# A relational graph transformer on one core: silu on ScalarE, weighted residuals ahead of time, and statistics instructions for the normalisations

**Profiler page.** The page is one execution under the profiler, slowest core; times in us unless marked ns, Lnnn a source line. Parts: engine busy times, 40 slices in busy tenths (PEclk is TensorE's granted clock), DMA queues, the critical chain, the costliest instruction groups (busy, mean ns, idle before and its releaser), DMA issues.

```text
span 2725.1 us, 44605 instructions
## 1 busy us (share of the span) xinstructions
PE 1718.2 (63%) x9046; PEld 1404.3 (52%) x9046; DVE 1645.0 (60%) x3881; ACT 966.1 (35%) x1628; POOL 1843.0 (68%) x1910
## 2 busy tenths in 40 slices
PE   1663367666766676666477376767667666667564
PEld 0331356555655565656344265656556556556353
DVE  5322376766666666767456377666666666766464
ACT  0331243333334333433255243433333343333231
POOL 5666777777777777776434777777777777777342
PEclk9986677766776776677689677666677776767655
DMA  5854788887878787887244688888888887887310
GB/s 120 222 161 129 222 249 248 249 235 230 251 231 243 225 256 230 243 237 214 62 164 195 198 252 256 236 238 252 238 234 251 246 236 235 255 236 226 99 24 12
DMA packets 635408, 568.37 MB, mean 209 GB/s; under 512 B 105589, under 2 KB 561981, under 8 KB 628806
## 3 DMA queue, kind: packets, MB, share of 16 engines
q0 software_dynamic: 92896, 268.20, 33.2%
q1 hardware_dynamic: 258008, 152.27, 19.9%
q10 hardware_dynamic: 284250, 145.56, 18.5%
HBM read 391.49 MB, written 190.83 MB: 214 GB/s over the span
## 4 chain that ended last, share of the span: by engine, by line
PE 39%; ACTq 18%; issue 16%; ACT 9%; SPq 5%; POOL 5%; DVE 4%; DMA 4%; POOLq 0%; DVEq 0%
PE ps L1035 19%; ACTq L1240 8%; PE ps L989 7%; ACTq L1241 7%; ACT small L1229 4%; ACT small L1271 3%; ACTq L1276 3%; PE ps L890 2%; PE ps L1020 2%; SPq L607 2%; SPq L608 2%; PE ps L1021 2%; PE ps L1010 2%; PE ps L870 1%; POOL x_slots L685 1%
## 5 line engine op out<-in xcount | busy, mean ns | idle before, releaser
L753 POOL DMA_INDIRECT big<-line_table,slot_idx x1568 | 1505.3, 960 | 505.0 <-issue 464.4
L1035 PE MATMUL ps<-big 128*128 128x136 f32 x3136 | 656.5, 391 | 6.8 <-DVE big L1705 3.3
L1035 PEld LDWEIGHTS ps<-big 128*128 128x128 f32 x3136 | 623.9, 293 | 51.3 <-issue 50.0
L989 PE MATMUL ps<-big,small 128*128 128x128 f32 x3136 | 538.7, 325 | 99.7 <-DMA big<-q_table 67.9
L989 PEld LDWEIGHTS ps<-big,small 128*128 128x128 f32 x3136 | 464.8, 228 | 116.3 <-issue 79.6
L1229 ACT ACTIVATE small<-small,part_minus 128x1024 f32<-128x1024 bf16 x196 | 223.5, 1140 | 701.6 <-issue 657.4
L1705 DVE TENSOR_TENSOR big<-big,ps 128x512 f32<-128x512 f32 x392 | 243.1, 682 | 284.4 <-ACT small L1253 279.2
L1271 ACT ACTIVATE small<-ps 128x408 f32<-128x408 f32 x588 | 266.0, 471 | 373.3 <-PE ps L1035 370.1
L1010 PE MATMUL ps<-ident,small 128*128 128x128 f32 x98 | 46.2, 472 | 523.7 <-ACT small L1246 494.0
L1659 DVE TENSOR_TENSOR big<-big,ps 128x512 f32<-128x512 f32 x392 | 265.0, 676 | 77.7 <-PE ps L989 63.6
L1010 PEld LDWEIGHTS ps<-ident,small 128*128 128x128 f32 x98 | 17.7, 181 | 542.4 <-ACT small L1246 511.5
(11 more groups left out here) (238 smaller groups left out, 1770.5 us busy)
## 6 DMA issues: line engine op xcount, KB each, us to landing
row_table<-small ACTq DMA_DIRECT2D x196, 408.0 KB
big<-q_table SPq DMA_DIRECT2D x1078, 64.0 KB
small<-rel_rows SPq DMA_DIRECT2D x98, 512.0 KB
big<-q_table ACTq DMA_DIRECT2D x490, 64.0 KB
row_table<-small ACTq DMA_DIRECT2D x98, 272.0 KB
big<-line_table,slot_idx POOLq DMA_INDIRECT x1568
small<-reset_rows SPq DMA_DIRECT2D x196, 64.0 KB
small<-row_table SPq DMA_DIRECT2D x196, 8.5 KB
```

Source lines behind the costliest of these rows:

```text
L753: pool.indirect_dma_start(out=lines[:, e.b, t, :], out_offset=None, in_=line_table, in_offset=bass.IndirectOffsetOnAxis(ap=slot_idx[e.b][: ...
L989: mm = pe.matmul(bank(j % 2, P, t % QT * P, (t % QT + 1) * P), spread[:, t, :], window[e.u][:, t, :], start=True, stop=True)
L1035: mm = pe.matmul(bank(2 + (UNITS * e.r + unit) % BANKS, P, at, at + SUMS), hot[e.u][:, t, :], lines[:, e.b, t, AT_SUMS:LINE], start=True, ...
```

**Timings so far.**

| | before |
|---|---|
| median of 3 runs | 2718.8 us |
| the profiled execution, its own time | 2726.9 us |
| its span | 2725.1 us |
| PE busy | 1718.2 us (63%) |
| DVE busy | 1645.0 us (60%) |
| ACT busy | 966.1 us (35%) |
| POOL busy | 1843.0 us (68%) |
| node and output stage between the edge stages, about | 1330 to 1516 us |
| head stage, about | 2572 us to the end |
| granted TensorE clock, 1366 to 1516 us | 0.92 of full speed |
| granted TensorE clock, 2600 to 2680 us | 0.54 of full speed |
| DVE's wait for PE in the first turn of the edge stage of layer 0 | 10.90 us |

**Reference program.**

```python
def gt_layer(x, src, dst, ntype, etype, Wk, Wq, Wv, Wa, pri, Watt, Wmsg, skip, g, b):
    k, q, v = (typed_linear(x, ntype, W).reshape(n, H, HS) for W in (Wk, Wq, Wv))
    kw = rel_apply(k[src], etype, Watt)
    a = (kw * q[dst]).sum(-1) * pri[:, etype].T / SQRT_D
    ex = jnp.exp(a - segment_max(a, dst)[dst])
    alpha = ex / (segment_sum(ex, dst)[dst] + 1e-16)
    m = rel_apply(v[src], etype, Wmsg)
    agg = segment_sum(alpha[..., None] * m, dst)
    out = jax.nn.silu(typed_linear(agg.reshape(n, HID), ntype, Wa))
    al = jax.nn.sigmoid(skip[ntype])[:, None]
    out = out * al + x * (1.0 - al)
    mu = out.mean(-1, keepdims=True)
    var = ((out - mu) ** 2).mean(-1, keepdims=True)
    return (out - mu) / jnp.sqrt(var + EPS) * g + b
...
emb = x
for l in range(2):
    emb = gt_layer(emb, ...)
return layernorm(x + emb @ Wff + bff)
```

**Change tried.**

- ACT computes `Silu` in place of `Sigmoid`, so that DVE's product of the gate and the linear result (`gated`) is gone; the linear result's bank is free as soon as ACT has read it.
- The product of the residual with `1 - alpha` is made for all 32 tiles by DVE at the start of each edge stage (`residuals_weighted`), in place, and the mix becomes one instruction for each tile (`gate * alpha + residual`) in place of three for the batch.
- Mean and variance come from `bn_stats` and `bn_aggr` for each tile of 128 columns, in place of a sum, a small product, a subtraction, a square on ACT, a second sum and a small product. ACT's root takes epsilon as its bias.
- The normalisation is done by tile, with mean and reciprocal root as per-partition scalars: two instructions for a tile with gain and shift between the layers, one in the head stage. The last result is read from PSUM again.

```diff
@@ -301,8 +302,9 @@
         agg_t = big_arena.take([BN])
         gate = big_arena.take([BT, HID])
         mixed = big_arena.take([BT, HID])
-        squares = [big_arena.take([BT, HID]) for _ in range(2)]
-        stats = [big_arena.take([4, BT]) for _ in range(2)]
+        halves = [big_arena.take([BT, 6]) for _ in range(2)]
+        moments = [big_arena.take([BT, 2]) for _ in range(2)]
+        roots = [big_arena.take([BT]) for _ in range(2)]
         big_arena.used = 0
         x_again = big_arena.take([TILES_N, HID])
         current = [big_arena.take([BT, HID]) for _ in range(2)]
...
@@ -836,7 +834,7 @@
                 n = l * NBATCH + b
                 pe.wait_ge(s_atc, n + 1)
                 if n > 0:
-                    pe.wait_ge(s_yu, n)
+                    pe.wait_ge(s_ye, n)
                 if typed_before:
                     pe.wait_ge(s_qc, (l + 1) * NBATCH + typed_before)
                 for j in range(BT):
...
@@ -862,7 +860,7 @@
                     pe.wait_ge(s_kvc, n)
                     pe.wait_ge(s_qc, n)
                 if l > 0:
-                    pe.wait_ge(s_yu, min(b + 2, NBATCH))
+                    pe.wait_ge(s_ye, min(b + 2, NBATCH))
                 for j in range(BT):
                     part = slice(j * P, (j + 1) * P)
                     w = ds(type_of(b, j), 1)
...
@@ -969,7 +967,7 @@
                         pe.wait_ge(s_xa, 16)
                         pe.wait_ge(s_biasc, 1)
                     if b > 1:
-                        pe.wait_ge(s_cen2, b - 1)
+                        pe.wait_ge(s_res, b - 1)
                     for j in range(BT):
                         at = bank(4 + b % 2, P, j * HID, (j + 1) * HID)
                         pe.matmul(at, head_t[:, j * P:(j + 1) * P], wff_gain[:, :], start=True, stop=False)
...
@@ -1123,16 +1121,11 @@
                 act.wait_ge(s_y, n + 1)
                 if n > 0:
                     act.wait_ge(s_yu, n)
-                act.activation(gate.rearrange("p t c -> p (t c)"), ps[:, 3, 0:BN], ACT.Sigmoid).then_inc(s_ye, 1)
-
-            def squared(l, b):
-                n = l * NBATCH + b
-                act.wait_ge(s_cen, n + 1)
-                act.activation(squares[0], mixed, ACT.Square).then_inc(s_sq, 1)
+                act.activation(gate.rearrange("p t c -> p (t c)"), ps[:, 3, 0:BN], ACT.Silu).then_inc(s_ye, 1)
 
             def rooted(l, b):
                 act.wait_ge(s_var, l * NBATCH + b + 1)
-                act.activation(stats[0][:, 3, :], stats[0][:, 2, :], ACT.Sqrt).then_inc(s_sd, 1)
+                act.activation(roots[0], moments[0][:, :, 1], ACT.Sqrt, bias=eps_col[:, 0:1]).then_inc(s_sd, 1)
 
             def first_nodes_stage():
                 embedded(0, 0)
...
@@ -1155,11 +1148,9 @@
                 aggregates(o, 0)
                 gates(o, 0)
                 aggregates(o, 1)
-                squared(o, 0)
                 rooted(o, 0)
                 gates(o, 1)
                 embedded(l, 0)
-                squared(o, 1)
                 rooted(o, 1)
                 typed(l, 0)
                 flipped(l, 0)
...
@@ -1206,16 +1193,11 @@
                     if b + 2 < NBATCH:
                         aggregates(o, b + 2)
                         gates(o, b + 2)
-                result_squared(NBATCH - 1)
                 result_rooted(NBATCH - 1)
-
-            def result_squared(b):
-                act.wait_ge(s_cen2, b + 1)
-                act.activation(squares[1], result[b % 2], ACT.Square).then_inc(s_sq2, 1)
 
             def result_rooted(b):
                 act.wait_ge(s_var2, b + 1)
-                act.activation(stats[1][:, 3, :], stats[1][:, 2, :], ACT.Sqrt).then_inc(s_sd2, 1)
+                act.activation(roots[1], moments[1][:, :, 1], ACT.Sqrt, bias=eps_col[:, 0:1]).then_inc(s_sd2, 1)
 
             def skips_weighted(l):
                 act.wait_ge(s_late_in, 16 * 4 * (l + 1))
...
@@ -1326,6 +1308,7 @@
             dve.memset(zeros[:, :], 0.0).then_inc(s_edges_clear, 1)
             dve.memset(rel_mats[:, :, :, :], 0.0).then_inc(s_rel, 1)
             dve.memset(keep[:, :, :], RESET)
+            dve.memset(eps_col[:, :], EPS)
             dve.memset(no_place[:, 0:1], NO_POS).then_inc(s_zeros, 1)
             dve.memset(no_place[:, 1:2], NO_ROW).then_inc(s_zeros, 1)
...
@@ -1520,22 +1503,24 @@
                 dve.tensor_scalar(wff_gain[:, :], wff[:, :], last_cols[:, 0:1], None, ALU.mult).then_inc(s_head, 1)
                 dve.tensor_scalar(shift_cols[:, :], ones[:, :], last_cols[:, 1:2], None, ALU.mult).then_inc(s_head, 1)
 
-            def per_tile(k, row):
-                return stats[k][:, row, :].unsqueeze(2).broadcast_to([P, BT, HID])
-
-            def centred(k, source, out_ap, done):
-                chained(dve.tensor_reduce(stats[k][:, 0, :], source, AX.X, ALU.add))
-                chained(dve.tensor_scalar(stats[k][:, 0, :], stats[k][:, 0, :], 1.0 / HID, None, ALU.mult))
-                dve.tensor_tensor(out_ap, source, per_tile(k, 0), ALU.subtract).then_inc(done, 1)
-
-            def variances(k, squared, n, done):
-                dve.wait_ge(squared, n + 1)
-                chained(dve.tensor_reduce(stats[k][:, 1, :], squares[k], AX.X, ALU.add))
-                dve.tensor_scalar(stats[k][:, 2, :], stats[k][:, 1, :], 1.0 / HID, EPS, ALU.mult, ALU.add).then_inc(done, 1)
-
-            def deviations(k, roots, n):
-                dve.wait_ge(roots, n + 1)
-                chained(dve.reciprocal(stats[k][:, 3, :], stats[k][:, 3, :]))
+            def measured(k, source, done):
+                for j in range(BT):
+                    own.step(dve.bn_stats(halves[k][:, j, :], source[:, j, :]))
+                own.wait()
+                for j in range(BT):
+                    ins = dve.bn_aggr(moments[k][:, j, :], halves[k][:, j, :])
+                ins.then_inc(done, 1)
+
+            def deviations(k, rooted, n):
+                dve.wait_ge(rooted, n + 1)
+                chained(dve.reciprocal(roots[k], roots[k]))
+
+            def residuals_weighted(l):
+                dve.wait_ge(s_et, NBATCH * (l + 1))
+                chained(dve.tensor_scalar(alpha_part[:, :], alpha[:, :], -1.0, 1.0, ALU.mult, ALU.add))
+                for b in range(NBATCH):
+                    tiles = slice(b * BT, (b + 1) * BT)
+                    own.step(dve.tensor_tensor(emb[:, tiles, :], emb[:, tiles, :], alpha_part[:, tiles].unsqueeze(2).broadcast_to([P, BT, HID]), ALU.mult))
 
             def aggregates(l, b):
                 n = l * NBATCH + b
...
@@ -1552,52 +1537,44 @@
                                             den_inv[:, j, :].unsqueeze(2).broadcast_to([P, HEADS, HS]), ALU.mult)
                 ins.then_inc(s_ag, 1)
 
-            def gated(l, b):
+            def mixes(l, b):
                 n = l * NBATCH + b
                 dve.wait_ge(s_ye, n + 1)
                 if n > 0:
                     dve.wait_ge(s_emb, n)
-                y_ps = ps[:, 3, 0:BN].rearrange("p (t c) -> p t c", t=BT)
-                dve.tensor_tensor(mixed, y_ps, gate, ALU.mult).then_inc(s_yu, 1)
-
-            def mixes(l, b):
-                n = l * NBATCH + b
-                rows_now = emb[:, b * BT:(b + 1) * BT, :]
+                for j in range(BT):
+                    t = b * BT + j
+                    ins = dve.scalar_tensor_tensor(out=mixed[:, j, :], in0=gate[:, j, :], scalar=alpha[:, t:t + 1], in1=emb[:, t, :], op0=ALU.mult, op1=ALU.add)
+                ins.then_inc(s_yu, 1)
                 dve.wait_ge(s_yu, n + 1)
-                chained(dve.tensor_tensor(mixed, mixed, rows_now, ALU.subtract))
-                chained(dve.tensor_tensor(mixed, mixed, alpha[:, b * BT:(b + 1) * BT].unsqueeze(2).broadcast_to([P, BT, HID]), ALU.mult))
-                chained(dve.tensor_tensor(mixed, mixed, rows_now, ALU.add))
-                centred(0, mixed, mixed, s_cen)
+                measured(0, mixed, s_var)
 
             def embeddings(l, b):
                 n = l * NBATCH + b
+                dve.wait_ge(s_var, n + 1)
+                for j in range(BT):
+                    own.step(dve.scalar_tensor_tensor(out=mixed[:, j, :], in0=mixed[:, j, :], scalar=moments[0][:, j, 0:1], in1=gain[:, :],
+                                                      op0=ALU.subtract, op1=ALU.mult))
                 deviations(0, s_sd, n)
-                chained(dve.tensor_tensor(mixed, mixed, per_tile(0, 3), ALU.mult))
-                chained(dve.tensor_tensor(mixed, mixed, gain[:, :].unsqueeze(1).broadcast_to([P, BT, HID]), ALU.mult))
-                dve.tensor_tensor(emb[:, b * BT:(b + 1) * BT, :], mixed, shift[:, :].unsqueeze(1).broadcast_to([P, BT, HID]), ALU.add).then_inc(s_emb, 1)
+                for j in range(BT):
+                    ins = dve.scalar_tensor_tensor(out=emb[:, b * BT + j, :], in0=mixed[:, j, :], scalar=roots[0][:, j:j + 1], in1=shift[:, :],
+                                                   op0=ALU.mult, op1=ALU.add)
```

(59 more changed lines are left out.)

**Outcome.** The kernel now needs 0.83% less time.

| | before | after |
|---|---|---|
| median of the comparison | 2720.03 us (2717.51 to 2721.44, 4 runs) | 2697.42 us (2693.92 to 2699.71, 4 runs) |
| ratio | | 0.9917, 95% interval 0.9900 to 0.9934 |
| span of the profiled execution | 2725.1 us | 2693.7 us |
| DVE busy | 1645.0 us | 1615.1 us |
| ACT busy | 966.1 us | 955.4 us |

The account below looks back on a forecast made before the run. The prediction held that in the two stages without edges one engine waits for the next. Head stage 18 us plus between the edge stages 9, minus 1 for edge stages, is 26 off 2718.8: 2693 us, 8 in 10 within 2682 to 2706.

Parts of the forecast that it names:

- the squares and sums: Head stage: two squares and the sums lie in PE's 5.2 us wait before its transposes, and they go.
- Which engine limits the head turn afterwards: Head turn: ACT limits; gate, table load, root, then DVE's reciprocal and four normalisations, about 3.4 us; saves 1.8 us a turn.
- The rest of the head stage: Head stage: six turns give 11 us; the first turn, last two and last result some 7 us more.
- Between the edge stages: Layer 0 outputs with layer 1 nodes: 4 us gate to transpose, 3.5 us over five turns, 1.5 us first turn.
- The extra pass in the edge stages: Edge stages: DVE's added 5.8 us per layer falls into waits for PE; charged 1 us in all.
- The strongest way to the other side: Edge pipelines delayed in full (12 us), statistics at 0.6 us eat the rest: about 2726 us; chance of slower 0.03.

**Why the prediction was right, and which terms were off.**

The forecast was 2693 us, 26 us off, within 2682 to 2706. The kernel takes 2697.4 us, 22.6 us less than before, ratio 0.9917 (0.9900 to 0.9934).

**The main cause.** A batch's variance no longer passes through ScalarE's in-order program behind a later batch's gate. In the kernel before, in a turn of the head stage, VectorE had the centred rows ready at 2622.74 us, but their square stood in ScalarE's program behind the gate of the next batch, and that waited 7.50 us for PE (timeline of the kernel before; the third row is ScalarE's square of the centred rows):

```profile
2622.05 0.69 DVE L1529 TENSOR_TENSOR big<-big 128x512 f32<-128x512 f32 x1
...
2628.96 0.60 ACT L1126 ACTIVATE big<-ps 128x512 f32<-128x512 f32 x1 [7.50 <-PE ps L843]
2629.45 0.62 ACT L1131 ACTIVATE big<-big 128x512 f32<-128x512 f32 x1
...
2630.18 0.69 DVE L1533 TENSOR_REDUCE big<-big 128x4 f32<-128x512 f32 x1 [1.60 <-ACT big L1131]
```

The square came 6.7 us after its input was ready, and VectorE's sum, aggregation, a second sum and the normalisation then ran while PE was idle. With statistics instructions VectorE measures the batch itself at once, and PE's wait in a turn falls from 5.22 to 3.73 us. With the statistics and the per-tile normalisation alone the kernel took 2697.2 us, ratio 0.9926 (0.9908 to 0.9943): the whole gain, within the interval. With silu, weighted residuals and the light mix alone it took 2715.9 us, ratio 0.9998 (0.9987 to 1.0009): none of it. And the kernel before with the same instructions, only the square and its sum issued ahead of the gate and the sum between the edge stages moved behind an aggregation, took 2704.1 us, ratio 0.9946 (0.9928 to 0.9964), with a head turn of 15.03 us against 16.59 before and 15.10 after the change. So in the steady turns of the head stage it is the order that paid, not the cheaper instructions. The same holds for the five turns between the edge stages that follow the third aggregation: 116.8 us before, 111.9 us reordered, 111.7 us after. The prediction had the squares and sums on the path and said that they go; that the place in the order is what puts them there, and that they can stay, it did not see. What the whole change adds beyond the order, 2 us in the head stage and 5 us between the edge stages, lies where a batch's chain is exposed. One such place is the last batches of the head. The other is the first output of layer 0, where the third aggregation stands 16.8 us behind the first row gather and not 20.3 us as in the kernel before and the reordered one. That output is not owed to the statistics alone: with them alone it is 18.5 us, with silu and the light mix alone 18.6 us.

**Which engine limits the head turn afterwards.** The step was: gate, table load, root, reciprocal, four normalisations, about 3.4 us, and 1.8 us saved in a turn. The chain is this one; VectorE is done with its own work 1.6 us before the root's result is there. It takes 3.73 us and saves 1.49 us. Two sizes were off. Four normalisations with two per-partition scalars take 1.11 us, and I had priced them like the four aggregations, 0.90 us. The root takes 0.30 us with a column as its bias, and I had taken 0.20. The table load was right: with the root replaced by a square, so that no table is switched, the turn fell to 13.67 us.

The root itself still stands in the old place. In the timeline of the kernel after:

```profile
2585.58 0.38 DVE L1511 BATCH_NORM_AGGREGATE big<-big 128x2 f32<-128x6 f32 x4
...
2593.56 0.60 ACT L1124 ACTIVATE big<-ps 128x512 f32<-128x512 f32 x1 [7.50 <-PE ps L841]
2594.18 1.28 ACT L1128 ACT_TABLE_LOAD   x1
2595.47 0.30 ACT L1128 ACTIVATE big<-big,eps_col 128x4 f32<-128x4 f32 x1
```

The variances that the root reads are ready at 2585.96 us, and the root starts 9.5 us later, behind the next batch's gate. So what is left of PE's wait has the same form as what was taken away. No run moved the root ahead of the gate, and what that would give is not shown.

The page "ScalarE: Activation LUTs" of the Trainium skill, in "Table sets: the hidden batching unit", says that sigmoid and sqrt anchor different sets. The trace of the kernel before agrees, with 15 loads ahead of gates and 15 ahead of roots for 16 batches, and the kernel after, with silu, has as many. The section "What ACT_TABLE_LOAD costs" of that page of the Trainium skill counts 1283 ns for the load and a further 1380 ns of draining, 2.66 us for a switch. Here the gate ends at 2594.16, the load runs from 2594.18 for 1.28 us and the root starts at 2595.47, and taking the switch away gave 1.43 us a turn, the load and some 0.1 us by which the next instruction now overlaps the gate; so the measurement decides for the load alone. The same section of the Trainium skill adds about 93 ns for a per-partition pointer operand; the trace agrees, the root went from 0.20 to 0.30 us with its bias.

**The rest of the head stage.** Six turns were to give 11 us and the first turn, the last two and the last result 7 us, 18 in all; the stage lost 11.2 us, and this is the term that was most mis-sized. From the first transposes to those of the seventh batch it is 94.99 us before and 87.14 after, 7.9 us: five times 1.49 us, and 0.4 us for the turn of the seventh batch, where PE had waited only 4.18 us before the change. (Each of the two traces has one turn that is 3.5 us shorter than the others; these cancel.) The other 7 us came to 3.3 us. The first output gave 0.6 us (26.35 to 25.73 us from the first row gather), as in both kernels the root stands behind the second batch's gate in ScalarE's program, the very mechanism that I had not looked for there. The last two steps gave 1.6 and 1.1 us.

**Between the edge stages.** The step was 4 us from the first output, 3.5 us from the sum ahead of the aggregation in five turns and 1.5 us from the first turn, 9 us. Measured: 9.5 us, of them 3.6 up to the third aggregation, 5.0 in the five turns behind it (116.8 to 111.7 us) and 0.9 in the rest. The total came out closer than its terms: the five turns gave more than was forecast, the first output and the rest less. A turn lost 1.0 us and not 0.7. The sum and the small product behind it are 0.8 us of that (from VectorE's copy to the aggregation it is 1.93 us before and 1.14 us after); where the rest comes from is open. The statistics instructions were priced at 0.20 to 0.25 us; four take 0.87 us, and four aggregating ones 0.38 us.

**The extra pass in the edge stages.** The step was that 5.8 us of VectorE per layer fall into its wait for PE, at 1 us in all. The pass takes 5.4 us. In layer 1 it falls there: the wait is 2.57 us with it and 7.70 us without it. In layer 0 it falls into another wait, of 4.52 us for the transfer of a small input, and the wait for PE stays (10.43 us with the pass, 10.54 us without it); that there was a wait just there was luck. The charge of 1 us was not needed, and without the pass the kernel took 2694.8 us, ratio 0.9918 against 0.9917.

Taken together, the two stages were to give 27 us and gave 20.7 us in the profiled executions; the head stage alone is 6.8 us short, and the range was wide enough for it.

**The strongest way to the other side** needed both edge pipelines delayed in full and statistics at 0.6 us each. Neither came: the first by the run without the pass, the second by 0.22 us for one.

**What to carry to other kernels.**

- Look in the trace for an instruction whose input is ready long before it runs, behind another that waits in the same in-order program, and for one that stands ahead of what another engine waits for without being needed yet. Changing the order adds no instruction: here the square and its sum moved ahead of the gate gave 9.1 us in the head stage, and the sum moved behind the aggregation 4.8 us between the edge stages, of 20.7 us in all. Instructions on the engine that already has the data do it too, and save the way through the other engine.
- Work taken off an engine inside its wait for another was worth nothing here, and work put into such a wait cost nothing: a product and three passes over a batch replaced by one instruction for each tile, some 1.7 us less of VectorE in a turn, gave ratio 0.9998, and 5.4 us more per edge stage cost nothing that can be measured. Price a change by the wait that ends last in its own stage.
- Where two profiled executions are compared, cut them into stages first. Here 10.7 of the 31.4 us between them lay in stages that scatter by as much.

**What the runs showed of the hardware.**

- Four per-tile instructions are not priced alike: a tensor-by-tensor product of 128x128 floats takes 0.90 us for four, a subtract and multiply with two per-partition columns 1.11 us from SBUF and 1.37 us from PSUM, a multiply and add with one column and a tensor 1.14 us. A single pass over 128x512 takes 0.69 us. Splitting a pass by tile to use a column costs 0.2 to 0.7 us.
- Six of the seven traces have exactly one short turn in the head stage (the kernel without the root has none). In the kernel before it is the second, 13.10 us against 16.59; the granted clock from 2606 to 2616 us is 0.84 of full speed, and it is 0.50, the level of 1.2 GHz, from 2590 to 2604 and from 2620 to 2632 us. In the kernel after it is the sixth, 11.64 us against 15.10, with a granted clock of 0.93 from 2645 to 2653 us. What starts it was not tried.
